# A four-stage transformer layer on eight cores: identity ahead of the tiles, network weights called one by one, first tile of a block normalised a block ahead

### What is the reference?

```python
x = x + attn_a(layernorm(x))   # 16 heads, causal in windows
x = x + ffn(layernorm(x))      # routed slots, below
x = x + attn_b(layernorm(x))   # RWKV-like recurrence
x = x + ffn(layernorm(x))

def ffn(x):                    # S: 64 slots x 1024
    h = gelu(concat([x, mean(S)]) @ w1 + b1)
    alpha = softmax over the top 8 of (h @ w2 + b2) / (abs(tau) + 0.1)
    si = (alpha.T @ x) / alpha.sum(tokens)
    S_new = gru(si, S, Wih, Whh)
    y = layernorm(S_new + attention(S_new; wq, wk, wv))
    return alpha @ (y @ wvp) @ wo
```

### What was edited?

Three things change. The identity matrix gets an event of its own and is fetched ahead of the first tiles; the other constants are waited for later, where they are first used. The large weights of a network are no longer all called at its beginning: one is called behind each root of a tile. And in the order of a network, the first tile of a block has its statistics, root and normalising a block earlier, behind the block's last other tile; the second tile's statistics and normalising stand ahead of EX and TB.

```diff
     def load_consts():
-        n = 5 * 16
+        n = 4 * 16
...
-            for dst, src in ((identb, "identb"),
-                             (maskA, "maskA"),
+            for dst, src in ((maskA, "maskA"),
...
         def pe(t):
-            t.wait_ge(ctx.sem["LDM"], ctx.c["LDM"])
+            nx.ident.wait_ge(t, 0)
...
             for u in head:
                 unit(u)
+            t.wait_ge(ctx.sem["LDM"], ctx.c["LDM"])
...
         def act(a):
+            a.wait_ge(ctx.sem["LDM"], ctx.c["LDM"])
...
-            v.wait_ge(ctx.sem["LDM"], ctx.c["LDM"])
             stat(0)
             stat(1)
...
             for u in head[12:]:
                 evict(u)
+            v.wait_ge(ctx.sem["LDM"], ctx.c["LDM"])
...
+            nx.ident.inc(s_.dma_start(out=identb[:], in_=dram["identb"][:, :]), 0)
             for g in range(4):
                 ldx(g)
             consts(s_)
...
+            m0 = 4 * (b + 2)
             return [
-                ("GM", b, 0), ("LS", n[0]), ("LR", n[0]), ("TA", b - 1),
-                ("LS", n[1]),
-                ("GM", b, 1), ("LN", n[0]), ("LR", n[1]),
+                ("GM", b, 0), ("LS", n[1]), ("LR", n[1]), ("TA", b - 1),
+                ("GM", b, 1), ("LN", n[1]),
                 ("EX", b - 1),
                 ("LT", n[0]),
-                ("GM", b, 2), ("TB", b - 1), ("LS", n[2]), ("LN", n[1]),
-                ("LR", n[2]),
+                ("GM", b, 2), ("LS", n[2]), ("LR", n[2]), ("TB", b - 1),
                 ("LT", n[1]),
                 ("GM", b, 3), ("LS", n[3]), ("LN", n[2]), ("LR", n[3]),
-                ("LT", n[2]), ("LN", n[3]),
+                ("LN", n[3]),
+                ("LT", n[2]), ("LS", m0), ("LR", m0),
                 ("AT", b - 1),
                 ("SI", c[0]), ("SI", c[1]), ("SI", c[2]), ("SI", c[3]),
+                ("LN", m0),
                 ("H", b, 0), ("LT", n[3]), ("LM", b), ("H", b, 1),
             ]
...
-        for b in range(-1, NBLK + 1):
+        for b in range(-2, NBLK + 1):
...
-            e_w["v"].inc(gp.dma_start(out=wv_[:], in_=rows(dram["fwv"])), 0)
-            e_w["vp"].inc(gp.dma_start(out=wvp_[:], in_=rows(dram["fwvp"])), 0)
-            e_w["o"].inc(gp.dma_start(out=wo_[:], in_=rows(dram["fwo"])), 0)
+            calls = [(e_w["v"], 0, wv_[:], dram["fwv"][:, :]),
+                     (e_w["vp"], 0, wvp_[:], dram["fwvp"][:, :]),
+                     (e_w["o"], 0, wo_[:], dram["fwo"][:, :])]
             if not first:
-                for i in range(3):
-                    e_wih[i].inc(gp.dma_start(
...
+                calls += [(e_wih[i], 0, Wih[i][:],
+                           dram["fWihT"][:, i * 1024:(i + 1) * 1024])
+                          for i in range(3)]
-            e_w["qk"].inc(gp.dma_start(out=wqk[:, :, 0:256], in_=rows(dram["fwq"])), 0)
-            e_w["qk"].inc(gp.dma_start(out=wqk[:, :, 256:512], in_=rows(dram["fwk"])), 1)
+            calls += [(e_w["qk"], 0, wqk[:, :, 0:256], dram["fwq"][:, :]),
+                      (e_w["qk"], 1, wqk[:, :, 256:512], dram["fwk"][:, :])]
+            calls = iter(calls)
             for tok in order:
                 if tok[0] == "LR":
...
+                    for e, n, dst, src in itertools.islice(calls, 1):
+                        e.inc(gp.dma_start(out=dst, in_=rows(src)), n)
```

More of the change, by code:

```diff
@@ L1 @@
 import contextlib
+import itertools
 import numpy as np
@@ L235, in __init__ @@
         self.onesf = sb("onesf", (1, 128), F32)
+        self.ident = Ev(ctx, "n_id", [0], 16)
         w = slot[:].rearrange("p a b -> p (a b)")
@@ L1390, in pool @@
                         in_=rows(dram["fWhhT"][:, i * 1024:(i + 1) * 1024])), 0)
-            e_w["v"].inc(gp.dma_start(out=wv_[:], in_=rows(dram["fwv"])), 0)
-            e_w["vp"].inc(gp.dma_start(out=wvp_[:], in_=rows(dram["fwvp"])), 0)
-            e_w["o"].inc(gp.dma_start(out=wo_[:], in_=rows(dram["fwo"])), 0)
+            calls = [(e_w["v"], 0, wv_[:], dram["fwv"][:, :]),
+                     (e_w["vp"], 0, wvp_[:], dram["fwvp"][:, :]),
+                     (e_w["o"], 0, wo_[:], dram["fwo"][:, :])]
             if not first:
-                for i in range(3):
-                    e_wih[i].inc(gp.dma_start(
-                        out=Wih[i][:],
-                        in_=rows(dram["fWihT"][:, i * 1024:(i + 1) * 1024])), 0)
-            e_w["qk"].inc(gp.dma_start(out=wqk[:, :, 0:256], in_=rows(dram["fwq"])), 0)
-            e_w["qk"].inc(gp.dma_start(out=wqk[:, :, 256:512], in_=rows(dram["fwk"])), 1)
+                calls += [(e_wih[i], 0, Wih[i][:],
[4 more added lines that the diff above has]
+            calls = iter(calls)
             for tok in order:
```

### What did one profiled run look like?

The page is one execution under the profiler, slowest core; times in us unless marked ns, Lnnn a source line. Parts: engine busy times, 40 slices in busy tenths (PEclk is TensorE's granted clock), DMA queues, the critical chain, the costliest instruction groups (busy, mean ns, idle before and its releaser), DMA issues.

```text
span 2274.9 us, 43100 instructions; the slowest of 8 cores (2259.1 to 2274.9 us)
## 1 busy us (share of the span) xinstructions
PE 1765.3 (78%) x14642; PEld 994.0 (44%) x14810; DVE 1378.2 (61%) x2321; ACT 1080.7 (48%) x1707; POOL 849.8 (37%) x699
## 2 busy tenths in 40 slices
PE   3979989999876663478888888888888888767656
PEld 1434444444443332244555555555555555433321
DVE  4445656665355643766666777766667777546546
ACT  0047576665733422155655555556555555445410
POOL 2000000000021203376566677666666776432100
PEclk9989999999889976689899999999999999879975
DMA  8612323235379998311122112221122111379789
GB/s 180 104 31 69 103 87 105 102 104 118 106 165 205 216 175 159 102 38 57 48 74 75 65 48 66 75 75 50 72 75 66 47 66 66 75 175 219 155 269 336
DMA packets 92583, 251.65 MB, mean 111 GB/s; under 512 B 13232, under 2 KB 21425, under 8 KB 92372
## 3 DMA queue, kind: packets, MB, share of 16 engines
q1 hardware_dynamic: 51876, 178.98, 24.2%
q0 software_dynamic: 35888, 53.13, 16.2%
q10 hardware_dynamic: 4608, 16.78, 2.1%
HBM read 234.10 MB, written 67.90 MB: 133 GB/s over the span
## 4 chain that ended last, share of the span: by engine, by line
PE 53%; DVE 12%; issue 11%; POOL 9%; ACT 9%; DMA 4%; DVEq 0%; ACTq 0%; SPq 0%; POOLq 0%
PE bF L1931 11%; PE aF L456 6%; PE aF L497 5%; PE f_F L1021 4%; PE bF L1941 3%; ACT Wslot L554 3%; PE aO L512 3%; PE aS L531 3%; PE bF L2045 3%; POOL xout L1832 2%; POOL xout L1836 2%; POOL htok L2507 2%; DVE b_m L2308 1%; PE f_C L1042 1%; PE aF L464 1%
## 5 line engine op out<-in xcount | busy, mean ns | idle before, releaser
L554 ACT ACTIVATE Wslot<-aS,cvals_s 128x1024 bf16<-128x1024 f32 (+3 forms) x384 | 327.5, 900 | 175.0 <-PE aS L531 173.9
L1931 PE MATMUL bF<-xout,Wslot 128*128 128x256 bf16 x2048 | 270.3, 292 | 21.9 <-ACT hfeat L2166 8.3
L1832 POOL TENSOR_TENSOR xout<-b_m,b_hf 128x1024 bf16<-128x1024 bf16 x128 | 250.3, 1967 | 64.7 <-DVE b_m L2308 64.6
L1931 PEld LDWEIGHTS bF<-xout,Wslot 128*128 128x128 bf16 x2048 | 205.1, 104 | 84.4 <-issue 47.5
L732 POOL TENSOR_SCALAR ave<-amv 128x1 f32<-128x1 f32 x36 | 9.2, 257 | 481.9 <-DVE amv L570 481.9
L2308 DVE TENSOR_TENSOR b_m<-bB,b_xx 128x1024 bf16<-128x1024 f32 x128 | 155.6, 1216 | 52.5 <-PE bB L1893 50.5
L531 PE MATMUL aS<-aQf,aKf 64*128 64x512 bf16 (+3 forms) x768 | 132.3, 340 | 25.3 <-ACT Wslot L554 18.8
L512 PE MATMUL aO<-aVaug,Wslot 128*128 128x65 bf16 x2304 | 129.2, 198 | 25.7 <-DVE Wslot L636 25.3
L2166 ACT ACTIVATE hfeat<-bF 128x512 bf16<-128x512 f32 x128 | 76.2, 595 | 150.5 <-PE bF L1931 150.4
L2496 POOL TENSOR_TENSOR b_rk<-hfeat 128x1024 bf16<-128x1024 bf16 x32 | 69.9, 2185 | 191.3 <-ACT hfeat L2166 191.3
L2045 PE MATMUL bF<-Wslot,b_ygT 128*128 128x512 bf16 x466 | 119.3, 393 | 15.0 <-issue 7.1
(11 more groups left out here) (328 smaller groups left out, 3835.4 us busy)
## 6 DMA issues: line engine op xcount, KB each, us to landing
xin<-x1d SPq DMA_DIRECT2D x64, 512.0 KB, 5.4
xin<-x3d SPq DMA_DIRECT2D x36, 512.0 KB, 9.5
xin<-x SPq DMA_DIRECT2D x32, 512.0 KB, 4.2
xout<-x SPq DMA_DIRECT2D x32, 512.0 KB, 5.2
x1d<-xout SPq DMA_DIRECT2D x32, 512.0 KB, 3.2
x2d<-xin SPq DMA_DIRECT2D x32, 512.0 KB, 2.7
xin<-x2d SPq DMA_DIRECT2D x32, 512.0 KB, 3.7
x3d<-xin SPq DMA_DIRECT2D x32, 512.0 KB, 5.4
```

Of the source, the lines that this page charges most:

```text
L554: e_ex.inc(a.activation(Pk[:, :, qo:512], psS[i % 2][:, :, 0:512 - qo], AF.Exp, bias=cvals[:, 1:2], scale=0.125), s)
L1832: return eng.tensor_tensor(dst, mm[:].rearrange("p (a o q) -> p a o q", a=2, o=2), hf[n % 2][:, 2 * s:2 * s + 2, :].unsqueeze(1).broadcast_to(
L1931: mm = t.matmul(ps[:, o * 256:(o + 1) * 256], w[:, dc, oc * 128:(oc + 1) * 128], mixb[:, sl, dc, :], start=(dc == 0), stop=(dc == NDC - 1))
```

### How long did it take before?

| what | us |
|---|---|
| median of three runs (lowest, highest) | 2281.48 (2276.55, 2341.12) |
| profiled execution, own time | 2276.45 |
| profiled execution, span of the slowest core | 2274.9 |
| TensorE matmul busy / VectorE busy / ScalarE busy | 1765.3 / 1378.2 / 1080.7 |
| first network: first block product to the end of its blocks | 656.05 to 809.88 |
| second network: block products of blocks 1 to 7 begin at | 2031.71, 2051.22, 2069.51, 2088.48, 2106.91, 2124.01, 2141.10 |
| busy share of DMA engines, 2106 to 2124, 2124 to 2141, 2141 to 2160 | 1.05, 0.94, 0.39 |
| last of the second network's weights (fwk) landed | about 2141 |
| middle part of the second network begins | 2165.78 |

### Faster or slower?

Run time went down by 0.69%.

The changed kernel took 2261.96 us, the median of 7 runs (fastest 2257.36), against 2276.3 us for the kernel before in its 7 runs (fastest 2272.68). The ratio is 0.9931, 95% interval 0.9914 to 0.9947: faster by 0.7%, inside 2%. Timed again later, the changed kernel had a ratio of 0.9919 (0.9889 to 0.9949).

The account below looks back on a forecast made before the run. Three places, each bound differently: constants and weight at the start, transfers in the first network, waits for the small weight and second tiles in the second. 7 + 1 + 3 + 10 = 21 us off 2281.5 gives 2260.5; predicted 2261, 2246 to 2277.

Parts of the forecast that it names:

- start: Start of the kernel: normalising and transposing run ahead of the constants, then the first projection waits for its weight; 7 us gained.
- first network: First network: blocks may shorten, but transfers, with the last recurrent weight landing at 832.2, set the end; 0 to 2 us.
- small weight: Second network: TensorE stood 5.66 us for the small weight called just ahead of eight large ones; calling those later returns about 3.
- second network's blocks: Second network: the new order removes each block's wait for its second normalised tile; 1.2 us for each of eight blocks, 10 together.
- The way to the other side: Weights called behind tiles leave their queue empty; the first network's last weight lands 15 us later, everything behind moves: 2288 us.

### Why was the prediction right?

The prediction was 2261 us, in a range of 2246 to 2277, and the time was 2262. That the level came within 1 us is luck: it was counted from the 2281.5 us of three runs, where seven put the kernel before at 2276.3, and this 5.2 us too much and a gain forecast about 6 us too large cancelled. The gain was forecast at 21 us (start 7, first network 1, small weight 3, second network's blocks 10) and measured at 14.3 (15.7 by the ratio).

The main cause of the outcome is the new order of a network's work, which normalises a block's first tile a block ahead and its second ahead of the softmax: alone, it gave a ratio of 0.9937 (0.9911 to 0.9964), and the second network's blocks took 122.7 us with it, against 133.2 before and 120.7 in the full change. Fetching the identity first is the second cause: alone 0.9974, with attention A over 8.2 us earlier. Calling the weights one by one gained nothing that is clear of the noise: alone 1.0034. The three ratios multiply to 0.9945, inside the interval of the whole change (0.9914 to 0.9947).

- **The start: 7 us forecast, 7.1 measured.** The argument was that normalising and transposing move ahead of the constants, and that the key weight then sets the start. So it was: VectorE began at 7.56 instead of 24.97 us, and TensorE stood 7.69 us for the weight. The forecast that the weight would be later for sharing the DMA engines with the sooner tiles held too: 28.6 us in landing instead of 23.8, with four more tiles called while it was under way. The Trainium skill, page "DMA: Bandwidth & Descriptors", section "Issuing engines are not separate DMA queues", says that transfers started by different engines run on the same 16 DMA engines and interleave; this trace agrees, with those 4.8 us. The match to a tenth is chance: at the first attention scores the gain was 4.7 us, and it was 7.1 only at the end of attention A, whose middle the sum left alone; in the changed kernel's second profile it was 9.4 there.
- **The first network: a gain of 0 to 2 us forecast, 1.5 lost in one profile and 2.4 gained in another.** (These are medians of what each core took; with the medians of points in time the first is a loss of 3.2.) The argument was that transfers set the end, so that shorter blocks give next to nothing. That was right. The blocks became 5.5 us shorter (153.4 to 147.9), and the end was set by the last recurrent weight, for which TensorE waited 7.0 us (3.6 in the second profile). Calling two weights that are needed later, fwvp and fwo, behind the recurrent ones shows it: beside the changed kernel on one chip the wait of 3.6 us vanished and the first network shrank from 188.7 to 183.3 us. Only the size was off. The transfer did not end at a fixed time after the stage began: the same 19.9 MB took 175.9 us before, 179.7 in the changed kernel's first profile and 176.6 in its second. So the forecast of "0 to 2" had no room for what an execution varies by. How much of the wait the order brings alone is less well known: with the order alone it was 0.9 us, in one profile.
- **The small weight in the second network: 3 us forecast, 1.3 to 2.0 measured, and not clear of the spread.** On core 4 it took 7.2 us in landing instead of 10.46, and TensorE's wait fell from 5.66 to 2.40 us, as forecast. As a median of the cores the first block product came 10.7 us after attention B instead of 12.7, and with the new calls alone 10.8. But it came after 12.8 us in another kernel with the new calls (fwvp and fwo late) and after 11.3 in one with the old calls (identity alone). The forecast had taken one core for all, and the one that waited longest: before the change, three of the eight cores already began within 11 us. It also counted eight large weights behind the small one, where six have 2048 KB and two 512.
- **The second network's blocks: 10 us forecast, 12.5 measured.** The argument was that every block waits for its second normalised tile, 3.93 us in the one read, and that the new order takes this away; it did. The forecast of 1.2 us for each block was a reading of VectorE's busy time, 13 us of a block; it was too careful, since VectorE now waits only 1.07 us for the exponential in the block read, and that block closes in 14.81 us. With the first tile left in its own block the blocks took 125.6 us: 7.6 us come from taking the second tile out from behind the softmax (with the third's statistics, moved too), 4.9 from having the first one ready a block ahead.
- **What was not in the sum.** Attention B, whose code is unchanged, took from 1122.0 to 1129.2 us as a median of cores over the nine profiles, and more with the identity first (1125.1 to 1129.2) than without (1122.0 to 1123.8); why is not shown. 2.0 us were lost there in the profile compared. By its medians the changed kernel gained 14.8 us: 7.1 at the start, minus 3.2 in the first network, minus 2.0 to the end of attention B, and 12.9 in the second network against the 13 forecast. So the gap to 21 lies in the first network, 4.2 us below its term, and in attention B.
- **The way to the other side** was that the weight queue runs empty once its calls stand behind tiles, for 2288 us. It did not come: in the profile of the changed kernel the queue had no gap above 1.2 us in the first network's 180 us, and with the calls alone TensorE waited for no recurrent weight. The same trace shows why: the three weights called ahead of them took 46.4 us in landing (median), and the last call behind a root was made at 658.29 us, 17 us after theirs.

### What carries over to other kernels?

Before counting a shorter loop as a gain, look at what the next stage needs and when its last transfer lands: where the DMA engines are full from the start of a stage to its last weight, a shorter loop can turn into a wait, and the cure is the order within the queue, what is needed last called last. Inside a block, look for work whose input has long been there but which stands in an engine's list behind a step that waits for another engine (here a normalising behind a softmax that waits for its exponential), and put it into that wait. Constants that are small but called behind large tiles hold up whoever waits for all of them at once; give what is needed first its own semaphore and call it first.

### What did the runs show of the hardware?

A wait of TensorE can cost more than its length. In the changed kernel, core 4, TensorE had been idle from 52.65 to 56.10 us, ahead of the value projection. The windows give the length, the busy times of the five engines and then the granted clock, DMA share and GB/s. First the changed kernel, with its first stretch split below, then the kernel before:

```profile
56.10:71.70 15.60, 15.60 (x65) 6.72 (x66) 4.86 (x7) 0.00 (x0) 0.00 (x0) 0.89 1.06 175
71.70:85.50 13.80, 13.80 (x65) 6.27 (x64) 5.53 (x8) 0.00 (x0) 0.00 (x0) 1.00 0.90 138
...
56.10:59.40 3.30, 3.30 (x8) 1.13 (x9) 0.00 (x0) 0.00 (x0) 0.00 (x0) 0.50 1.06 211
59.40:71.70 12.30, 12.30 (x58) 5.59 (x57) 4.86 (x7) 0.00 (x0) 0.00 (x0) 1.00 1.06 165
```

```profile
59.90:73.70 13.80, 13.72 (x63) 6.23 (x64) 5.47 (x8) 0.00 (x0) 0.00 (x0) 1.00 1.07 193
```

The same number of products took 15.60 us at a mean clock of 0.89 and 13.80 us at 1.00 right after: for the first 3.3 us behind the wait the clock was 0.50, the lower of its two levels of 1.2 and 2.4 GHz, and 1.00 from there. Before, the value projection had followed without that wait and took 13.8 us at 1.00. Of the 3.8 us that this core gained at the start of the value projection, 1.8 were gone at its end.

The rate at which a queue's bytes are carried varied by some 2% between two executions of one kernel (179.7 and 176.6 us for the same 19.9 MB, worked out from the packets of the weight queue), and the wait of TensorE behind them was 7.0 and 3.6 us. A single profile is not enough to size a wait for a transfer that lands just in time.

The place in a queue set the landing time: called at about the same moment, a weight of 2048 KB landed after 70.1 us with two others of that size ahead of it and after 39.1 us with these two behind it.
